# Position scatters that write a spare row instead of an index out of bounds

## The diff under test

Every edge now has a row inside a longer `pos_tab`. The last edge of a node writes `pos_tab[dst]` as before; each other edge writes a spare row of its own, behind the N rows that are read. The row is `keep * (spare - dst) + dst` with `spare` = N + the edge's place, from an iota on GpSimd and a copy and a subtraction on VectorE in setup.

```diff
-NOWHERE = 1 << 20
+POS_TAB = N + NU * U
...
-            in_=pos[:, T + n:T + n + 1], in_offset=None, bounds_check=N - 1, oob_is_err=False,
+            in_=pos[:, T + n:T + n + 1], in_offset=None, bounds_check=POS_TAB - 1, oob_is_err=False,
...
-                sp.dma_start(K.pos_tab.rearrange("(p a) c -> p (a c)", p=POS_ROWS), no_edge[:]).then_inc(fills_out, 16)
+                sp.dma_start(K.pos_tab[0:N, :].rearrange("(p a) c -> p (a c)", p=POS_ROWS), no_edge[:]).then_inc(fills_out, 16)
...
             @block.gpsimd
             def _(pool):
+                nc.gpsimd.iota(spare_i[:], [[1, U]], base=N, channel_multiplier=U).then_inc(spare_set, 1)
                 nc.gpsimd.memset(K.edgeT[:], 0.0).then_inc(edge_zero, 1)
...
             @block.vector
             def _(dve):
+                dve.wait_ge(spare_set, 1)
+                nc.vector.tensor_copy(spare[:], spare_i[:]).then_inc(spare_vec, 1)
                 dve.wait_ge(index_in, 16 * len(index_loads))
...
+                dve.wait_ge(spare_vec, 1)
+                nc.vector.tensor_tensor(spare[:], spare[:], dst_f[:, 1:U + 1], ALU.subtract).then_inc(spare_vec, 1)
...
-                nc.vector.tensor_scalar(keep[:], K.same[:, 1:U + 1], float(NOWHERE), None,
-                                        ALU.mult).then_inc(vec, 1)
+                dve.wait_ge(spare_vec, 2)
+                nc.vector.tensor_tensor(keep[:], K.same[:, 1:U + 1], spare[:], ALU.mult).then_inc(vec, 1)
...
-        self.pos_tab = dram("pos_tab", (N, 1), I32)
+        self.pos_tab = dram("pos_tab", (POS_TAB, 1), I32)
```

More of the change, by code:

```diff
@@ L263, in setup @@
         keep = t.sb("keep", [NU, U])
+        spare_i = t.sb("spare_i", [NU, U], I32)
+        spare = t.sb("spare", [NU, U])
         no_edge = t.sb("no_edge", [POS_ROWS, N // POS_ROWS], I32)
@@ L281, in setup @@
         skip_nat, skip_done, edge_zero = t.sems("skip_turned", "skip_done", "edge_zero")
+        spare_set, spare_vec = t.sems("spare_set", "spare_vec")
         sel_set, split, fills_set, edge_set, fills_out, n2m_copied, ffn_centred = t.sems(
```

## The computation

```python
dst = jnp.minimum((50000 * jax.random.uniform(key, (50000,)) ** 2.0).astype(jnp.int32), 49999)
_o = jnp.argsort(dst, stable=True)
src, dst = src[_o], dst[_o]
...
alpha = jnp.einsum('ehc,ehc->eh', q[dst], kj) * scale
amax = jax.ops.segment_max(alpha, dst, num_segments=n)
expa = jnp.exp(alpha - amax[dst])
asum = jax.ops.segment_sum(expa, dst, num_segments=n)
alpha = expa / (asum[dst] + 1e-16)
msg = (v[src] + e) * alpha[..., None]
out = jax.ops.segment_sum(msg, dst, num_segments=n)
...
x = x + gnn(layernorm(x)) + mix(layernorm(x))
x = x + layernorm(x) @ weight.T + bias
```

## The kernel as it stood

| what | value |
| --- | --- |
| time, median of 3 | 3,509.99 us (3,507.61 to 3,518.74) |
| profiled execution: its time, its span | 3,497.06 us, 3,495.2 us |
| busy over the span: TensorE, VectorE, ScalarE, GpSimd | 88%, 85%, 55%, 68% |
| TensorE clock granted, mean | 0.971 |
| DMA traffic | 535.66 MB, 153 GB/s |
| scatters by GpSimd in project | 294, 300.0 us busy, mean 1,020 ns |
| DMA busy, 90 to 200 and 200 to 500 us (project) | 1.02, 1.03 |
| DMA busy, 1,100 to 1,400 us (attend) | 0.61 |
| DMA busy, 1,800 to 1,900 us (aggregate) | 0.96 |
| DMA busy, 2,200 to 3,495 us (combine) | 0.37 |

### Its profile

How to read it: one execution, slowest core, us unless ns; L and a number is a source line. 1 busy time by engine, 2 the same in 40 slices (tenths; PEclk the granted TensorE clock), 3 DMA queues, 4 the chain that set the end, 5 groups by cost and what they waited for, 6 DMA issues and landing times. The chain is left out here.

```text
span 3495.2 us, 82573 instructions
## 1 busy us (share of the span) xinstructions
PE 3062.2 (88%) x20325; PEld 2765.3 (79%) x20349; DVE 2960.9 (85%) x8073; ACT 1931.1 (55%) x4227; POOL 2382.7 (68%) x2687
## 2 busy tenths in 40 slices
PE   3777888799999999999246659999999999999999
PEld 2555666698888888888224449999999999999998
DVE  4666788688888888888777769999999999999998
ACT  2555666333323333223035558777777777777776
POOL 3767788677777777777123337777777777777775
PEclk9999999999999999999668989999999999999999
DMA  3999999765656665655149953333333333333432
GB/s 107 200 195 205 225 240 235 208 198 189 193 189 194 191 195 190 191 187 175 34 123 184 213 150 104 111 112 111 108 108 108 111 113 109 108 108 110 111 110 75
DMA packets 317926, 535.66 MB, mean 153 GB/s; under 512 B 72724, under 2 KB 141868, under 8 KB 317680
## 3 DMA queue, kind: packets, MB, share of 16 engines
q1 hardware_dynamic: 261428, 432.03, 44.9%
q0 software_dynamic: 56448, 103.06, 12.1%
HBM read 326.85 MB, written 208.03 MB: 153 GB/s over the span
## 5 line engine op out<-in xcount | busy, mean ns | idle before, releaser
L791 POOL DMA_INDIRECT at_kv<-kv_tab,at_idx x392 | 399.7, 1020 | 120.2 <-issue 119.2
L1437 POOL DMA_INDIRECT cb_ax<-run_tab,cb_last_edge x392 | 386.0, 985 | 132.1 <-issue 109.2
L797 POOL DMA_INDIRECT at_qd<-q_tab,at_idx x392 | 374.2, 955 | 119.6 <-issue 114.4
L998 ACT ACTIVATE at_ex<-at_z,minus_one 128x512 f32<-128x512 f32 x196 | 142.0, 724 | 428.3 <-DVE at_z L838 428.3
L960 PE MATMUL at_acc<-at_xn,at_phi 128*128 128x257 f32 x1568 | 372.2, 380 | 0.0
L225 POOL DMA_INDIRECT pos_tab<-pj_pos x294 | 300.0, 1020 | 79.9 <-issue 68.3
L179 PE MATMUL at_psK<-mixks_high,at_xnT_low 128*128 128x384 f32 x784 | 297.1, 379 | 41.4 <-DVE at_z L838 41.3
L960 PEld LDWEIGHTS at_acc<-at_xn,at_phi 128*128 128x128 f32 x1568 | 288.5, 190 | 32.5
L592 DVE TENSOR_TENSOR pj_pr<-pj_psP,b_kvqs 128x512 f32<-128x512 f32 (+1 forms) x392 | 191.1, 550 | 116.3 <-DMA q_tab<-pj_pr 115.3
L671 ACT ACTIVATE pj_xn<-pj_x,pj_mr 128x256 f32<-128x256 f32 x392 | 214.3, 596 | 114.4 <-DVE pj_mr L600 114.2
L180 PE MATMUL at_psK<-mixks_low,at_xnT_high 128*128 128x384 f32 x784 | 264.9, 338 | 0.0
(11 more groups left out here) (275 smaller groups left out, 11262.4 us busy)
## 6 DMA issues: line engine op xcount, KB each, us to landing
pj_x<-in_x_dram SPq DMA_DIRECT2D x98, 512.0 KB, 7.2
kv_tab<-pj_pr SPq DMA_DIRECT2D x98, 512.0 KB
at_x<-in_x_dram SPq DMA_DIRECT2D x98, 512.0 KB
cb_x<-in_x_dram SPq DMA_DIRECT2D x196, 256.0 KB, 3.2
out_dram<-cb_y SPq DMA_DIRECT2D x196, 256.0 KB
q_tab<-pj_pr SPq DMA_DIRECT2D x98, 256.0 KB
vj_tab<-at_vj SPq DMA_DIRECT2D x98, 256.0 KB, 2.2
skip_tab<-at_skip SPq DMA_DIRECT2D x98, 256.0 KB
```

Of the source, the lines that this page charges most:

```text
L791: nc.gpsimd.indirect_dma_start(out=kv[st.slot(6)][:, n, :], out_offset=None, in_=K.kv_tab[:, :], in_offset=bass.IndirectOffsetOnAxis(ap=id ...
L797: nc.gpsimd.indirect_dma_start(out=qd[st.slot(6)][:, n, :], out_offset=None, in_=K.q_tab[:, :], in_offset=bass.IndirectOffsetOnAxis(ap=idx ...
L1437: nc.gpsimd.indirect_dma_start(out=ax[st.slot(8)][:, n, 0, :], out_offset=None, in_=K.run_tab[:, :], in_offset=bass.IndirectOffsetOnAxis(a ...
```

## Expected

The prediction took the DMA engines to limit projection, with dropped lanes already travelling. It summed 3,510 us before, 1.0 us for setup and 0 for the scatters to 3,511 us, range 3,499 to 3,528 us.

## On the chip

Change in run time: +2.1%.

The changed kernel takes 3,584.29 us (median of 4, 3,571.8 to 3,588.66) against 3,508.8 us before (median of 4): a ratio of 1.0207, 95% interval 1.0171 to 1.0244, so 75 us slower. That is clear of noise, though the interval doesn't settle whether it is more than 2%. The shown execution took 3,588.66 us with a span of 3,586.8 us; the one shown of the kernel before lies 12 us under its median, so the two spans differ by 91.6 us and not by 75.

A forecast was written before the change was run, and what follows sets the result against it.

The forecast's parts named there:

- the lanes out of bounds travel already: Scatters in projection and aggregation: dropped lanes most likely move anyway (0.16 MB on the queue), so writing to spare rows adds nothing.
- The way to slower that it named: Scatters: lanes dropped after being counted; writing them adds 12 us in projection, about 17 us over all, 3,528 us; slower 0.19.
- projection is limited by its transfers: Projection, 90 to 640 us: table loads and stores take 99.5% of the engines' time, so added transfer time lengthens the stage.
- The sum: Whole kernel: 3,510 us plus 1.0 us for setup plus 0 for the scatters, 3,511 us.
- GpSimd's cost: Projection and aggregation: paid per instruction whatever the indices, 967 to 1,226 ns and 972 to 1,009 ns; no change expected.
- Setup: Before the index loads: the added 98x512 iota takes about 1.0 us and delays all loads by that much.
- The longer VectorE chain: Setup: a copy, a subtraction and a dearer product, about 1.5 us, hide in VectorE's 9.6 us wait for the weights.
- positions are off the path: Projection and aggregation: positions land 2.1 to 5.4 us after issue, with four buffers per stage, so they delay nothing.
- a faster end: Scatters: a faster time would need skipped lanes dearer than written ones, for which no row was seen; chance 0.12.

## Looking back

### Why the prediction was wrong

The main cause of the slowdown: the lanes that used to be dropped are now really written, and the lanes of one scatter (its 128 indices, each with a value of 4 bytes) write cells side by side in 512 bytes of memory. The loads and stores that run beside such writes take longer: between 90 and 250 us, in projection, a plain packet took 307 ns where it took 244 ns before and 246 ns with as many lanes written far apart. With the bounds check put back alone the kernel took 3,509.28 us; with all lanes written to the same table but 1,568 bytes apart it took 3,512.38 us; with them side by side 3,584.29 us.

- The step that failed was that the lanes out of bounds travel already, so that writing them adds nothing. The prediction read it from the queue, where the megabytes and packets per scatter had room for every lane. With nearly all lanes dropped the whole page still showed 56,448 packets and 103.06 MB on that queue, while the time fell to 3,402.86 us. The record counts a lane whether it is written or not, and can't tell.
- The way to slower that it named had the mechanism of the dropped lanes right but the price wrong. It took 2.8% of the engines' time, the scatters' own, and came to 17 us. The price is paid by the others: between 90 and 250 us a plain packet went from 244 to 307 ns (135 ns where almost nothing was written), while the scatters' own share stayed small, 2.2% in the changed kernel and 1.3% where almost nothing was written. VectorE's wait for the store of the tables rose from 115.3 to 175.8 us. The price also hangs on where the lanes go, from 5 us to 75 us for the same number, which no row of the kernel before prices. The range ended at 3,528 us and the time was 3,584 us.
- That projection is limited by its transfers, and that a cost there lengthens the run, was right, but 99.5% was read as traffic that fills the engines. With the writes away the same loads and stores ran at 237 GB/s with a DMA share of 0.67. So the share before, over 1.0 at 198 to 236 GB/s, was to a good part packets that took longer beside the scatters' writes. The uneven progress of the kernel before, 45 scatters in one stretch of 100 us and 54 in another, was already a sign of it.
- The sum had no term for aggregation, by the same step. It grew from 252.9 to 282.6 us in the traces, with one scatter per unit, again at a DMA share above 0.9 in most of it.
- GpSimd's cost was right: 965 to 1,225 ns per scatter, as before. Setup was right in sum: the weights' first use moved from 36.92 to 37.93 us, though the iota took 0.55 us and not the estimated 1.0, and two small fills behind it took 0.38 and 0.35 us where they had taken 0.10 each. The longer VectorE chain hid in the wait for the weights, which shrank from 9.62 to 8.51 us. That positions are off the path held nearly: landings took up to 13.8 us instead of 5.4, and VectorE waited 4.3 us for them in projection and 17.7 us in aggregation (7.5 before), but it waited 17.6 us there with the lanes apart too.
- That a faster end would need skipped lanes to be dearer than written ones was a sound objection; here the written ones are dearer.

What stays open is the level below. Eight groups of 64 bytes, 25,088 bytes apart, took 3,526.95 us, so sixteen cells that share 64 bytes explain part, and that the groups stand together in 512 bytes the larger part. Groups of 64 bytes side by side with one cell in each cost about 6 us, so it takes both. Whether the memory's banks or channels, or the order in which the sixteen engines take the lanes, makes the difference, no run here shows. The Trainium skill, in "DMA: Bandwidth & Descriptors", section "Specifications", states that a DMA transfer below 512 bytes is done as a read-modify-write. No run here shows that mechanism, and the size by itself doesn't give this cost: the same 4-byte writes cost 5 to 6 us with 64 or 1,568 bytes between them. The same page, in "Latency and other measured facts", offers channel aliasing as an unverified inference for plain copies at large power-of-two pitches; no run here shows whether anything of that kind is at work.

### What to carry to other kernels

In this kernel a skipped lane of a scatter was cheaper than one written beside its neighbours, by 75 us for some 22,000 lanes, and the counts of packets and bytes didn't tell the two apart; the run with the lanes dropped did. Where a scatter has to write dummy lanes of a few bytes, lay the targets of one scatter apart: 16 bytes were enough here to take the cost from 75 to about 12 us. Side by side they slow the loads and stores that run beside them. A DMA share near 1 isn't proof that the stage is at its limit: compare the time per packet and the rate with a stretch or a run in which nothing small is written.

### What the runs showed that was not expected

The scatters move 0.2 MB of 535.66 MB (392 x 128 x 4 bytes), and with nearly all lanes dropped the kernel was 105 us faster than before (3,507.6 against 3,402.86 us), 44.5 us of it in projection and 58.1 us in aggregation by the traces. Part of this could go with positions laid apart in the table; that wasn't tried, and the read of the table in combine would have to follow. The DMA share fell from 1.01 to 0.67 while the rate rose from 198 to 237 GB/s in the same stretch, 160 to 260 us.
